# A gated cross-attention kernel on one core: opening without rotary tables, low weight halves by accumulating transfers, large transfers moved

## The diff under test

- The four tables are gone. Rotations multiply by cosine and sine, broadcast over the heads, and by the rms factor in one scalar_tensor_tensor; the norm weight enters in the step before. Keys of batch 0 and 1 are rotated and transposed before the queries.
- Weights have buffers of their own (w_in, which w_lo overlays). Of the pieces of o the low half is the old subtraction, on VectorE. For a, w and b ScalarE writes the high half and then its negative into w_lo, and GpSimd issues a transfer that adds the weights from memory to it.
- Small opening loads are split between the queues of SyncE and ScalarE. o is loaded in the opening, a between the stacks and the shift rows of batch 0 (on its second reading, the adding transfer, behind the shift rows), w and b behind the shift rows. The query stacks of batch 0 are issued by both queues, and rows, context, values and residual of the first batches at other places.

```diff
-        q_cos = sb("q_cos", [TILES, DIM])
-        q_sin = sb("q_sin", [TILES, DIM])
-        k_cos = sb("k_cos", [TILES, CTX])
-        k_sin = sb("k_sin", [TILES, CTX])
+        qw_b = sb("qw_b", [DIM])
+        kw_b = sb("kw_b", [CTX])
+        trig = sb("trig", [2, TILES, HD])
...
-        k_hi, k_lo = roped[:, 0, 0:SEQ], roped[:, 0, SEQ:2 * SEQ]
+        k_hi, k_lo = (k[:, :, :].rearrange("p t c -> p (t c)") for k in (k_norm, k_rope))
...
@@ sync, here == "NX"
+                    sp.wait_ge(S["q_step"], due("q_step", 0, 5))
+                    load_rows(1)
+                    sp.wait_ge(S["k_step"], due("k_step", 0, 2))
+                    load_ctx(1)
+                    sp.wait_ge(S["k_lo_ready"], due("k_lo_ready", 0))
+                    sp.wait_ge(S["q_lo_ready"], due("q_lo_ready", 0))
+                    for g in range(KV):
+                        stack_queries(sp, g, ((0, 1), (0,))[g % 2])
+                    load_values(0)
+                    load_res(0)
+                    return
...
@@ tensor
                 if F:
+                    pe.wait_ge(S["w_w_added"], 16)
                     base(0, 0, 4)
...
-                    for u in range(3):
+                    for u in (2, 0, 1):
                         qk_transposed(u)
...
                 if here == "ANX":
-                    wait_all_split(pe)
                     pe.wait_ge(S["expand_ready"], 1)
+                    pe.wait_ge(S["constants"], 1)
                 if F:
+                    pe.wait_ge(S["w_b_added"], 16)
                     delta_high(0)
...
                     y_transposed(1)
+                    pe.wait_ge(S["w_a_added"], 16)
...
@@ scalar
+            def minus_hi(c):
+                act.wait_ge(S["w_hi_done"], c + 1)
+                nc.scalar.mul(w_part(w_lo, c), w_part(w_hi, c).bitcast(F32), -1.0
+                              ).then_inc(S[f"w_{W_PIECES[c][0]}_negated"], 1)
...
@@ scalar, here == "NX"
-                    for c in range(len(stage)):
-                        load_weights(act, c)
-                    for c in range(3):
+                    load_weights(act, "o")
...
+                    high_keys()
+                    high_queries(0)
+                    split_hi(0)
+                    high_queries(1)
+                    split_hi(1)
...
+                    for g in range(KV):
+                        stack_queries(act, g, ((2,), (1, 2))[g % 2])
+                    for c in range(2, 6):
+                        load_piece(act, c)
+                    for c in range(2, 4):
                         split_hi(c)
+                        minus_hi(c)
+                    return
...
@@ scalar, here == "ANX"
+                    nc.scalar.mul(minus_max[0:TILES * HEADS, :].bitcast(F32R), bank("maxT", 0)[0:TILES * HEADS, 0:P],
+                                  -1.0).then_inc(S["minus_ready"], 1)
+                    for c in range(4, 6):
                         split_hi(c)
+                        minus_hi(c)
+                    act.wait_ge(S["shift_stacked"], due("shift_stacked", 0))
+                    load_weights(act, "w")
+                    load_weights(act, "b")
+                    for u in range(12):
+                        exponentials(u)
+                    high_keys()
+                    high_queries(0)
+                    quotient_hi(0)
+                    high_queries(1)
+                    quotient_hi(1)
+                    for c in range(6, 8):
+                        split_hi(c)
+                        minus_hi(c)
+                    high_y(0)
+                    split_hi(8)
+                    high_y(1)
+                    minus_hi(8)
+                    for c in range(9, 12):
+                        split_hi(c)
+                        minus_hi(c)
+                    return
...
@@ vector, rotate_queries
-                    dve.tensor_scalar(normed, x_next[:, t, :], aggr[:, t, 0:1], rms[:, 0, t:t + 1],
-                                      ALU.subtract, ALU.mult).then_inc(S["q_step"], 1)
+                    dve.scalar_tensor_tensor(out=normed, in0=x_next[:, t, :], scalar=aggr[:, t, 0:1], in1=qw_b[:, :],
+                                             op0=ALU.subtract, op1=ALU.mult).then_inc(S["q_step"], 1)
...
-                        dve.tensor_tensor(halves(product, s), halves(normed, 1 - s), halves(q_sin[:, t, :], s),
-                                          ALU.mult).then_inc(S["q_step"], 1)
+                        turn = sin[:, t, s * HD // 2:(s + 1) * HD // 2].unsqueeze(1).broadcast_to([P, HEADS, HD // 2])
+                        dve.scalar_tensor_tensor(out=halves(product, s), in0=halves(normed, 1 - s), scalar=scale,
+                                                 in1=turn, op0=ALU.mult, op1=ALU.mult).then_inc(S["q_step"], 1)
...
-                    tables(dve, "q_tables", HEADS, qw_b, q_cos, q_sin)
-                    dve.wait_ge(S["q_tables"], 4 * TILES)
+                    dve.wait_ge(S["vectors_loaded"], 32)
+                    dve.wait_ge(S["trig_loaded"], 16)
+                    dve.wait_ge(S["rooted"], due("rooted", n))
+                    rotate_keys(n, None)
+                    rotate_queries(n, 0, 0, False, "k_roped")
+                    rotate_queries(n, 0, 1, False)
+                    low_keys(n)
+                    rotate_queries(n, 1, 0, False)
+                    rotate_queries(n, 1, 1, False)
+                    low_queries(n, 0)
+                    low_queries(n, 1)
...
-                    split_lo(dve, 5)
-                    split_lo(dve, 6)
...
-                if here == "ANX":
-                    split_lo(dve, 7)
...
@@ gpsimd
+                def add_weights(name):
+                    pool.wait_ge(S[f"w_{name}_negated"], {"a": 4, "w": 2, "b": 4}[name])
+                    pool.dma_start(in_pieces(w_lo[name]), pieces(name), accum_op=ALU.add
+                                   ).then_inc(S[f"w_{name}_added"], 16)
...
-                    tables(pool, "k_tables", KV, kw_b, k_cos, k_sin)
-                    split_lo(pool, 0)
-                    split_lo(pool, 1)
-                    wait(pool, "k_lo_ready", 0)
+                    pool.wait_ge(S["k_lo_ready"], due("k_lo_ready", 0))
                     for g in range(KV):
                         stack_keys(pool, g, f"first_keys{g}")
-                    split_lo(pool, 4)
                     root(1)
+                    pool.wait_ge(S["shift_stacked"], due("shift_stacked", 0))
+                    add_weights("a")
...
+                if here == "ANX":
+                    pool.wait_ge(S["stacked3"], due("stacked3", 1))
+                    add_weights("w")
+                    add_weights("b")
```

More of the change, by code:

```diff
@@ L206, in build, with due @@
         ONCE = ("const_loaded", "trig_loaded", "expand_loaded", "vectors_loaded", "gates_loaded", "w_hi_done",
-                "w_lo_by_pool", "w_lo_by_dve", *(f"w{s}_loaded" for s in range(len(stage))), "q_tables", "k_tables", "gated", "constants", "expand_ready", "fills", *(f"first_keys{g}" for g in range(KV)), "exponents")
+                "w_o_split", *(f"w_{k}_{did}" for k in "awb" for did in ("negated", "added")), *(f"w_{k}_loaded" for k in "owb"), *(f"w_piece{c}_loaded" for c in range(2, 6)), "gated", "constants", "expand_ready", "fills", *(f"first_keys{g}" for g in range(KV)), "exponents")
         S = {k: sem(k) for k in (*PER, *ONCE)}
-        def wait(eng, name, batch, done=None):
-            eng.wait_ge(S[name], PER[name] * batch + (PER[name] if done is None else done))
+        def due(name, batch, done=None):
+            return PER[name] * batch + (PER[name] if done is None else done)
         def settled_wait(eng, name, batch, done=None):
@@ L221, in settled_wait, with stack_queries @@
             eng.wait_ge(S[name], value)
-        def stack_queries(eng, g):
-            for part, qs in enumerate((q_hi, q_lo, q_hi)):
+        def stack_queries(eng, g, parts=range(3)):
+            for part in parts:
+                qs = (q_hi, q_lo, q_hi)[part]
                 eng.dma_start(q_stack[part * HD:(part + 1) * HD, g * GROUP:(g + 1) * GROUP, :].bitcast(F32),
@@ L293, in settle @@
             def settle():
-                wait(eng, name, batch, count[0])
+                eng.wait_ge(S[name], due(name, batch, count[0]))
             return did, settle
         def halves(ap, s):
-            return ap.rearrange("p (g n s d) -> p g n s d", g=KV, s=2, d=HD // 2)[:, :, :, s, :]
+            return ap.rearrange("p (h s d) -> p h s d", s=2, d=HD // 2)[:, :, s, :]
         def run(eng, step):
@@ L405, in _ @@
             run(sp, step)
-            wait(sp, "x_out_free", BATCHES)
+            sp.wait_ge(S["x_out_free"], due("x_out_free", BATCHES))
         @block.tensor
@@ L490, in maxima_transposed @@
                 def maxima_transposed():
-                    wait(pe, "maxed", i)
+                    pe.wait_ge(S["maxed"], due("maxed", i))
                     ps = take("maxT", 0)
@@ L561, in chosen_sum @@
```

(83 more changed lines are left out.)

336 lines of the change are left out of this document (132 added, 204 removed).

## The program it belongs to

```python
def reference(x, ctx_512, g_xattn, g_ffn, q_norm_w, k_norm_w, w_out, A, B, W, bias):
    # attention: q = layernorm(x), k = v = ctx_512
    q = rms_norm(q, q_norm_w); k = rms_norm(k, k_norm_w)
    q = q * cos + rotate_half(q) * sin          # per head of 32
    k = k * cos + rotate_half(k) * sin
    scores = einsum('bgnqd,bgkd->bgnqk', q, k) * scale, causal
    x = x + tanh(g_xattn) * (softmax(scores) @ v) @ w_out.T
    # feed-forward with adapters, h = layernorm(x)
    vecs = einsum('arh,bsh->bsar', A, h)
    idx = top_k(norm(vecs), 4); routes = one_hot(idx).sum(-2) / 4
    v = einsum('bsa,bsar->bsr', routes, vecs)
    delta = einsum('bsa,ajr,bsr->bsj', routes, B, v)
    return x + tanh(g_ffn) * (h @ W.T + bias + delta)
```

## Where the time went without the edit

| | |
|---|---|
| time, median of 3 (range) | 485.96 us (485.21 to 486.54) |
| the profiled execution: time, span | 485.69 us, 483.9 us |
| busy: PE, DVE, ACT, POOL | 90%, 81%, 31%, 26% of the span |
| granted TensorE clock, mean | 0.993 |

### Its profile

The page is one execution under the profiler, slowest core; times in us unless marked ns, Lnnn a source line. Parts: engine busy times, 40 slices in busy tenths (PEclk is TensorE's granted clock), DMA queues, the critical chain, the costliest instruction groups (busy, mean ns, idle before and its releaser), DMA issues.

```text
span 483.9 us, 8517 instructions
## 1 busy us (share of the span) xinstructions
PE 435.1 (90%) x2678; PEld 329.0 (68%) x2678; DVE 390.4 (81%) x1137; ACT 151.5 (31%) x287; POOL 124.1 (26%) x128
## 2 busy tenths in 40 slices
PE   0146778999999999999999999999999999999997
PEld 0134248857896579748886689757984888558875
DVE  5979988989897989888997989798978883686062
ACT  0452521371026301360136202540237013610320
POOL 3473653040313122031214031212213111402100
PEclk9999898999999999999999999999999999999999
DMA  6775263200531044301530054103510153001001
GB/s 211 312 159 198 96 154 93 71 10 15 134 112 56 0 96 121 99 0 43 148 113 12 0 126 134 56 0 80 139 45 1 41 121 102 1 2 39 5 1 43
DMA packets 23445, 38.59 MB, mean 80 GB/s; under 512 B 4672, under 2 KB 11968, under 8 KB 23424
## 3 DMA queue, kind: packets, MB, share of 16 engines
q1 hardware_dynamic: 21888, 33.74, 25.3%
q10 hardware_dynamic: 1152, 4.19, 2.3%
q0 software_dynamic: 384, 0.39, 0.4%
HBM read 18.25 MB, written 4.19 MB: 46 GB/s over the span
## 4 chain that ended last, share of the span: by engine, by line
PE 37%; issue 23%; DVE 22%; ACT 7%; POOL 3%; SPq 3%; DMA 2%; DVEq 0%; PEldq 0%; PEld 0%; ACTq 0%; POOLq 0%
PE bank L426 15%; PE acc L426 14%; ACT probs L707 5%; PE bank L452 4%; POOL r_rms L1156 2%; PE bank L477 2%; DVE probs L879 2%; SPq L231 2%; DVE vecs L910 2%; ACT spread L755 1%; SPq L226 1%; DMA vecs<-in_kw 1%; DVE u_lo L957 1%; POOL probs L1147 1%; DMA k_stack<-roped 1%
## 5 line engine op out<-in xcount | busy, mean ns | idle before, releaser
L879 DVE CUSTOM_DVE_ANT_0 probs<-bank,const 128x128 f32<-128x128 f32 (+1 forms) x256 | 73.3, 351 | 8.9 <-PE bank L452 8.1
L1147 POOL TENSOR_SCALAR_AFFINE_SELECT probs<-probs 128x512 f32<-128x512 f32 x64 | 46.1, 755 | 93.8 <-ACT probs L707 93.7
L707 ACT ACTIVATE probs<-bank 128x512 f32<-128x512 f32 x96 | 49.1, 634 | 24.8 <-PE bank L513 24.8
L1156 POOL TENSOR_TENSOR r_rms<-r_rms,minus_half 128x1 f32<-128x1 f32 x16 | 21.5, 1346 | 128.6 <-DVE r_rms L993 128.6
L731 ACT ACTIVATE probs<-bank 128x512 f32<-128x512 f32 x32 | 19.1, 598 | 95.2 <-PE bank L426 95.2
L452 PE MATMUL bank<-k_stack,q_stack 96*128 96x256 f32 x256 | 41.5, 308 | 7.5 <-PEq L448 6.5
L452 PEld LDWEIGHTS bank<-k_stack,q_stack 96*128 96x128 f32 x256 | 37.2, 210 | 10.2 <-PEq L448 7.5
L426 PE MATMUL bank<-yT_hi,w_a_hi 128*128 128x256 f32 x256 | 41.7, 286 | 1.1 <-DVE maxima L879 1.1
L426 PE MATMUL bank<-yT_hi,w_a_lo 128*128 128x256 f32 x256 | 41.0, 282 | 0.0
L426 PE MATMUL bank<-yT_lo,w_a_hi 128*128 128x256 f32 x256 | 40.6, 281 | 0.0
L793 ACT CAST yT_hi<-bank 128x512 fp32r<-128x512 f32 x16 | 9.4, 588 | 97.9 <-PE bank L437 97.9
(11 more groups left out here) (129 smaller groups left out, 827.1 us busy)
## 6 DMA issues: line engine op xcount, KB each, us to landing
q_stack<-vecs SPq DMA_DIRECT2D x96, 128.0 KB, 2.3
x_next<-in_x SPq DMA_DIRECT2D x8, 512.0 KB, 3.5
x_res<-in_x SPq DMA_DIRECT2D x8, 512.0 KB, 3.4
out<-x_out SPq DMA_DIRECT2D x16, 256.0 KB, 2.1
k_stack<-roped SPq DMA_DIRECT2D x84, 32.0 KB, 1.9
probs<-in_weights ACTq DMA_DIRECT2D x3, 512.0 KB, 8.7
ctx_next<-in_ctx SPq DMA_DIRECT2D x8, 128.0 KB, 2.1
in_yT<-in_weights ACTq DMA_DIRECT2D x2, 512.0 KB, 6.9
```

Source lines behind the costliest of these rows:

```text
L707: nc.scalar.activation(to, bank("st", u)[:, :], ACT.Exp).then_inc(S["exp_done"], 1)
L879: dve.tensor_tensor_reduce(slot, ps[:, k * SEQ:k * SEQ + keys], mask[:, 2 * P - keys:2 * P], 1.0, LOWEST, ALU.add, ALU.max, maxima[:, t * ...
L1147: pool.affine_select(out=block_, in_=block_, compare_op=ALU.is_ge, fill=0.0, base=0, pattern=[[0, GROUP], [1, P]], channel_multiplier=-1). ...
L1156: pool.tensor_tensor(r_rms[:, t:t + 1], r_rms[:, t:t + 1], minus_half[:, 0:1], ALU.pow).then_inc(S["y_rooted"], 1)
```

## Timing with the edit

The edit cost 1.5% of the run time.

The kernel with the change takes 493.44 us (median of 4, 492.22 to 493.95) against 486.25 us in the same call; the ratio is 1.0146, 95% interval 1.013 to 1.0162. The forecast was 471.5 us, faster. The profiled execution took 492.22 us, the least of the four, so the lead that it shows in the opening is, if anything, above that of the others.

The account below looks back on a forecast made before the run. TensorE bounds the loop; in the first 80 us VectorE and transfers do, and there the change acts. Terms -4.5 - 4.2 + 0.5 - 2 - 6.5 + 2, about -14.5 us, gave 471.5 us, range 465.5 to 479.

Parts of the forecast that it names:

- the low halves of a would be there at 60 us: End of batch 0's step: low halves of a, due about 60 us and written from 37, have over 20 us.
- The rival named in the prediction: Adding transfers at 50 GB/s: a takes 40 us, TensorE waits some 15 for a, again for w; about 495 us; slower 0.09.
- The opening gives 8.2 us until the low halves are done: Batch 0 opening: rotations start 4.5 us earlier, key norms without GpSimd's split save 4.2, longer rotations cost 0.5.
- The stacks give 2 more: Batch 0 opening: key stacks go out before the queries and two queues issue the query stacks, 2 us less.
- Splits and contention of the next step give 6.5, ScalarE's passes take 2: Batch 0 step: splits leaving VectorE save 3.5 us, key product 2, rotations 1; four ScalarE passes before the exponentials cost 2.
- the 1 us expected from the rotations beside GpSimd: Step of batch 0: 1 us less from the rotations that had run beside GpSimd, part of the 6.5.
- Half a us more on VectorE per step falls into its waits: Loop: longer rotations add 0.5 us on VectorE per step, absorbed by its waits.

## Looking back

### Why the prediction was wrong

**The main cause: 2 MB of added weights, issued ahead of two transfers of 8 KB on the critical path, made them late.** The adding transfer of the b weights was issued at 78.5 us and landed at 99.0. The shift rows of batch 1 (the row maxima, two transfers of 8 KB) were issued at 87.7 us by another queue. They landed after 11.8 us instead of 1.9 (2.4 for the same two before the change), and TensorE could not start the transposed scores: it stood still for 8.8 us, and then restarted at half clock (0.50 granted, the lower of its two levels, 1.2 GHz, up to 105 us), and the delay grew from 2.5 us at the transposed scores to 5.3 at the attention sums, 2.7 us more. With the transfer of b issued behind these shift rows, and nothing else changed, the kernel took 483.3 us instead of 493.4, and was 0.56% faster than before the change (ratio 0.9944, 0.9927 to 0.9961). The Trainium skill, "DMA: Bandwidth & Descriptors", section "Issuing engines are not separate DMA queues", says that transfers begun by different engines end on the same 16 DMA engines and interleave. The traces agree: issued from another queue, the small transfers were late through b, but did not have to wait for all of it (with 512 KB of rows taken from ahead of them in their own queue they landed at about 96 us, b at 98.7).

**Through what b held them up is in part open.** In the traces of five kernels (before, after, with b copied plainly, with 512 KB of rows moved, with b behind the shift rows) the shift rows landed with the last 512 KB ahead of them in their own queue, or up to 1.2 us later; with b under way those 512 KB of rows took 13.3 us to land, where before the change they took 3.6 (99.6 us in the kernel after, the shift rows at 99.5 to 100.0). So the traces fit a chain in which b slows the rows, and the shift rows stand behind the rows. That b also delays a small transfer with nothing of size ahead of it in its queue is not shown.

**The step that failed: the added weights were checked for their own deadline only.** The prediction asked whether the low halves of a would be there at 60 us, and held slow adding to be dangerous through TensorE's waits for a and w. They were there in time: a, issued at 42.8 us and not at 37, landed at 65.3, ahead of its first use at 68.7, and w landed at 86.0, at the moment of its use, with 0.3 us of waiting. What the bytes did to others was not asked. The next small transfers on the path, the shift rows of batch 1, fall into b's 20 us, and their wait stood in the sum at nothing; it cost 8.9 us, and 2.7 more behind it. The rival named in the prediction, adding at 50 GB/s and 495 us, came near the time by luck: not one of its waits, some 15 us each for a and for w, came about. Adding moved 1 MB in 8.3 us (126 GB/s), 2 MB in 20.5 us beside other loads.

**How much of it is the adding, how much the place.** With b copied plainly (same bytes, same place) TensorE waited 3.9 us and the kernel took 488.4 us. With the adding kept, but the 512 KB of rows taken from ahead of the shift rows in their own queue, it waited 4.9 us and took 488.4 us. So slow adding, 13.0 us instead of 8.4 for b once w had landed, and the bulk in the small transfers' own queue share the wait; of the orders tried only b behind the shift rows removes it.

**"The opening gives 8.2 us until the low halves are done": 4.5 were measured.** This is a second step that failed. Together with the smaller misses told below it leaves the kernel at 483.3 us where the wait is gone, still above the range that ends at 479. The start of the rotations came 2.9 us earlier, not 4.5, since the rows of batch 0 landed 1.8 us later (VectorE's first statistics at 6.2 us, before at 4.4) and the key norm weight, third on ScalarE's queue, at 9.8 us. That the loads which two queues now issue side by side delay the rows is likely, but was not tried by itself. The key norms lost the 4.0 us that they stood beside GpSimd's work, as predicted. But the rotation of the queries grew from 5.15 us (12.85 to 18.0) to 6.6 us (11.9 to 18.5), 1.5 instead of 0.5, of which 0.3 is the keys' low half that now stands between the two tiles; besides, with the keys first, the transposition of the last query tile lies open at the end, and the low halves came 2.6 us after the last rotation, where it had been 1.6.

**"The stacks give 2 more": nothing.** The first scores came 4.9 us after the stacks' issue before, and 5.0 us after: two queues issued the twelve query transfers at once, but ScalarE's last issues took 1.15, 1.31 and 0.76 us, and the landing was no earlier.

**"Splits and contention of the next step give 6.5, ScalarE's passes take 2": 4.0 net in one trace, 2.5 in another.** ScalarE's passes over a were 1.05 us each, as estimated, the splits left VectorE, and the key product took 0.42 us instead of 2.45. From the first scores to the second high half of y the lead grew from 4.4 to 8.4 us, where 4.5 had been forecast. But the 1 us expected from the rotations beside GpSimd did not come. The eight selects of the softmax stay on GpSimd (6.85 us before, 7.47 after), and the rotation of the two query tiles of batch 1 took 8.2 us before, 8.6 after, and 11.4 in the kernel with b behind the shift rows, which differs only later. There two products of it took 5.39 us, where the kernel after took 1.51 (start, us, instruction; the first two lines are of the kernel with b behind the shift rows, the last two of the kernel after):

```profile
45.17 5.25 POOL L1196 TENSOR_SCALAR_AFFINE_SELECT probs<-probs 128x512 f32<-128x512 f32 x8
45.71 5.39 DVE L856 SCALAR_TENSOR_TENSOR scratch<-scratch,rms,trig 128x256 f32<-128x256 f32 x2
```

```profile
43.69 7.47 POOL L1193 TENSOR_SCALAR_AFFINE_SELECT probs<-probs 128x512 f32<-128x512 f32 x8
46.50 1.51 DVE L856 SCALAR_TENSOR_TENSOR scratch<-scratch,rms,trig 128x256 f32<-128x256 f32 x2
```

So the lead at the second high half of y was 7.1 us there (68.12 against 75.23). The clock does not explain it: the granted clock was 1.00 from 35 to 50 us in that trace, and 0.50 in that of the kernel after. In the other three kernels made from the one after, all of which differ from it only behind this point, one rotation instruction took 5.22 to 5.30 us beside the selects. So the 4.0 us of the kernel after are the most that any of the traces shows, and partly luck.

**The lead given back before the shift rows: not in the forecast.** Of 8.4 us 6.4 were left at the maxima of batch 1 (of 7.1 us 4.2 in the kernel with b behind the shift rows). The query and key stacks of batch 1 are 24 issues of about 0.6 us on one queue, which began only 2.6 us earlier than before (59.85 against 62.48), and ScalarE and then TensorE waited for the last of them (1.2 us on TensorE). That these issues are all of what was given back was not tried.

**"Half a us more on VectorE per step falls into its waits": most of it, not all.** In three steps of the loop, in the kernel with b behind the shift rows against the kernel before, the rotation's first instruction, with the norm weight in it, and the products with the sine:

```profile
L847 DVE SCALAR_TENSOR_TENSOR scratch<-x_next,aggr,qw_b 128x512 f32<-128x512 f32 x6 | 4.5, 745 | 0.0
L856 DVE SCALAR_TENSOR_TENSOR scratch<-scratch,rms,trig 128x256 f32<-128x256 f32 x12 | 5.3, 482 | 0.2
```

Before, they took 3.2 us (539 ns each) and 4.6 us (422 ns each). With the cosine's products and the key norms it is 0.9 us more per step, and a step grew from 52.85 to about 53.17 us. From batch 1 to batch 7 this is 1.4 us (317.7 against 316.3). That the longer rotations cause the longer step was not tried by itself.

**The sum.** Forecast -14.5 us (the terms as they stand add up to -14.7). Measured: -6.4 up to the maxima of batch 1, then +8.9 of waiting and +2.7 directly behind it, then +1.2 in the steps that follow: +6.4 of the +6.6 us between the profiled spans. Without the wait, with b behind the shift rows, the change gives -2.6 us, less than a fifth of the forecast. In the trace of that kernel the lead is 4.7 us at the first scores (forecast 10.2), 7.1 at the second high half of y (forecast 14.7), 4.2 at the maxima of batch 1, 3.8 at the first high half of y of batch 1, and 2.3 at that of batch 7. So the wait decides the sign, and accounts for about 10 of the 22 us between forecast and measurement; the opening accounts for 5.5, the step of batch 0 for 2.1, what was given back before the maxima of batch 1 for 2.9, and the steps behind for 2.

**Subtracting on GpSimd removes the stall and brings another.** With the low halves of w and b subtracted by GpSimd, at the place where the transfers were issued, the shift rows landed in 2.7 us, but the kernel took 490.1 us: a tensor_scalar of VectorE took 2.56 us instead of 0.55 and two rotation products 4.97 instead of about 1.0 beside the subtractions, and TensorE waited 4.2 and 3.6 us. The Trainium skill, "SBUF — State Buffer", section "SBUF: two separate sides", says that VectorE and GpSimd share one port pair as an exclusive lock held for a whole instruction, which a VectorE instruction needs in a two-port mode or with two inputs in SBUF. The trace agrees: GpSimd's first subtraction ran from 66.65 to about 69.1 us, and the tensor_scalar, begun at 66.71, ended at 69.27. With the transfers at their first place the kernel was slower than with the subtractions (493.4 against 490.1 us), with b behind the shift rows faster (483.3). So to move this work to the transfer engines was sound; its time of issue was not.

### What to carry to other kernels

When work is moved to transfers, do not only ask whether they land before their own use: list the small transfers on the critical path that are issued while the bulk is under way, on any queue, and give the bulk a place behind them. Look at their own queue too: bulk issued shortly ahead of them there lands late beside other bulk, and they landed with it. Here one wait on the shift rows' semaphore ahead of a 2 MB transfer, which still landed 5.7 us before its first use (107.6 against 113.3), was worth 10.2 us. A lead won in the opening counts only up to the next chain that did not move: here a row of 24 issues on one queue.

### What the runs showed of the hardware beyond what was expected

- An adding transfer from GpSimd's queue into SBUF: 1 MB in 8.3 us, 2 MB in 14.8 us (b behind the shift rows) to 22.5 us (a beside 3 MB of loads). After the landing of w, 2 MB took 13.0 us adding and 8.4 us plain. Its issue holds GpSimd only 1.3 to 1.8 us.
- Beside it the other transfers of the same moment landed late, not only the shift rows: 512 KB of rows took 13.3 us to land instead of 3.6, 128 KB of context 10.9 instead of 2.0.
- The shift rows landed with the last 512 KB ahead of them in their own queue, or up to 1.2 us after, in each of five traces.
- Beside eight selects of GpSimd (5.25 us in a row) two rotation products of VectorE took 5.39 us; where the selects were spread over 7.47 us they took 1.51.
- After 8.8 us of standing still TensorE's granted clock was 0.50 from 100 to 105 us and 0.90 from 105 to 110 us; without the stall it was 1.00 in that stretch.
